# Building the slot table of a mixture-of-experts stage after four shared tiles, in place of six

## The edit

The table is built after four tiles (`TABLE`). The chunks of weights are dealt to the tiles anew: none, then 2, 2, 3, 3, 3, 3, 4, 4, 4 for tiles 0 to 9. `half_hot` is built in tiles 1 and 2, one choice each. `lane_hot` and `half_hot` now lie together in the places of three experts, with no part in `work`, and ScalarE waits for the table's matmuls before chunk 8, in place of chunk 12. On TensorE, shared tiles 4 to 7 are a loop of two tiles an iteration. The routing bias is no longer one of the 33 weight loads at the start: it is loaded after the first stage, ahead of the first rows, into scratch space.

```diff
-    r_bias = sb("r_bias", [P, NE])
...
-    spread = experts[:, 4:6, :].rearrange("p e n -> p (e n)")
-    n_half, n_lane = TOPK * NTILE * 2 * NSLOT, TOPK * NTILE * P // 2
-    half_hot = spread[:, 0:n_half].bitcast(F16).rearrange("p (c t v j) -> p c t v j", c=TOPK, t=NTILE, v=2)
...
-    lane_rest = place2(n_lane - n_here).bitcast(F16)
...
+    spread = experts[:, 3:6, :].rearrange("p e n -> p (e n)")
+    n_lane, n_tile = TOPK * NTILE * P // 2, TOPK * NTILE * 2 * NSLOT
+    lane_hot = spread[:, 0:n_lane].bitcast(F16).rearrange("p (c t l) -> p c t l", c=TOPK, t=NTILE)
+    half_hot = spread[:, n_lane:n_lane + n_tile].bitcast(F16)\
+        .rearrange("p (c t v j) -> p c t v j", c=TOPK, t=NTILE, v=2)
...
+    r_bias = place3(NE)
...
-        wload(r_bias[:, :], rbias.partition_broadcast(P))
...
+        sp.dma_start(r_bias, rbias.partition_broadcast(P)).then_inc(S["consts_loaded"], 16)
         for t in range(FIRST):
             load_rows(t, t)
...
-                ins = nc.gpsimd.tensor_scalar(lane_hot(c, t), const("iota"), r_lane[:, c, t:t + 1], None,
+                ins = nc.gpsimd.tensor_scalar(lane_hot[:, c, t, :], const("iota"), r_lane[:, c, t:t + 1], None,
                                               ALU.is_equal)
...
-                ins = pe.matmul(ps[:, 7, 0:4 * NSLOT], lane_hot(c, t),
+                ins = pe.matmul(ps[:, 7, 0:4 * NSLOT], lane_hot[:, c, t, :],
                                 half_hot[:, c, t, :, :].rearrange("p v j -> p (v j)"),
                                 start=(c == 0 and t == 0), stop=(c == TOPK - 1 and t == NTILE - 1))
         ins.then_inc(S["slot_mm"], 1)
         pe.wait_ge(S["slots_read"], 1)
 
-        for t in range(TABLE, FIRST - 1):
-            tile(t, t % 2, 0, 0)
+        with pe.Fori(TABLE // 2, FIRST // 2 - 1) as i:
+            tile(i * 2, 0, 0, 0)
+            tile(i * 2 + 1, 1, 0, 0)
+        tile(FIRST - 2, 0, 0, 0)
         tile(FIRST - 1, 1, 0, 0, True)
...
-            if n == 3 * NCHUNK:
+            if n == 2 * NCHUNK:
                 act.wait_ge(S["slot_mm"], 1)
...
-        link(v.tensor_tensor(r_z, logits[:, :, :], bc(r_bias[:, :], 1, NTILE), ALU.mult))
+        dve.wait_ge(S["consts_loaded"], 32)
+        link(v.tensor_tensor(r_z, logits[:, :, :], bc(r_bias, 1, NTILE), ALU.mult))
...
-            if t in (1, 3):
-                half_of(t // 2)
+            if t <= TOPK:
+                half_of(t - 1)
             chunks(t, 1)
             hidden(t, 1)
             hidden_low(t, 1)
-            if t in (2, 4):
-                half_rows(t // 2 - 1)
-                half_tiles(t // 2 - 1)
+            if t <= TOPK:
+                half_rows(t - 1)
+                half_tiles(t - 1)
...
-WEIGHT_DMAS = 3 + 16 + 8 + 6
-TABLE = 6
-CHUNKS_AT = (0, 0, 3, 3, 3, 3, 4, 4, 4, 4)
+WEIGHT_DMAS = 3 + 16 + 8 + 5
+TABLE = 4
+CHUNKS_AT = (0, 2, 2, 3, 3, 3, 3, 4, 4, 4)
```

More of the change, by code:

```diff
@@ L310, in program @@
         .rearrange("p (c t d) -> p c t d", c=TOPK, t=NTILE)
-    spread = experts[:, 4:6, :].rearrange("p e n -> p (e n)")
-    n_half, n_lane = TOPK * NTILE * 2 * NSLOT, TOPK * NTILE * P // 2
-    half_hot = spread[:, 0:n_half].bitcast(F16).rearrange("p (c t v j) -> p c t v j", c=TOPK, t=NTILE, v=2)
-    n_here = 2 * EW - n_half
-    lane_here = spread[:, n_half:].bitcast(F16)
-    lane_rest = place2(n_lane - n_here).bitcast(F16)
-    def lane_hot(c, t):
-        at = (c * NTILE + t) * P
-        return lane_here[:, at:at + P] if at < 2 * n_here else lane_rest[:, at - 2 * n_here:at - 2 * n_here + P]
+    spread = experts[:, 3:6, :].rearrange("p e n -> p (e n)")
[3 more added lines that the diff above has]
+        .rearrange("p (c t v j) -> p c t v j", c=TOPK, t=NTILE, v=2)
     rt = [0]
```

## The computation

```python
def _L0_ffn_ref(x, shared_gate, shared_up, shared_down, routed_gate, routed_up, routed_down, Wr, routing_bias):
    def _expert(x, wg, wu, wd):
        return jax.nn.silu(x @ wg) * (x @ wu) @ wd
    ...
    shared_out = _expert(x, shared_gate, shared_up, shared_down)
    logits = x @ Wr * routing_bias
    probs = jax.nn.sigmoid(logits)
    scores, idx = jax.lax.top_k(probs, TOPK)
    scores = scores / scores.sum(-1, keepdims=True)
    ...
    for e in range(n_exp):
        combined = combined + _expert(xf, routed_gate[e], routed_up[e], routed_down[e]) * weights[:, e:e + 1]
    return shared_out + combined.reshape(b, s, d)
x = x + _L0_ffn_ref(_layernorm(x, axis=-1), ...)
```

## Where the time went without the edit

| | before |
|---|---|
| time, median of three | 2310.86 us |
| the profiled execution's own time | 2309.54 us |
| span of its trace | 2307.7 us |
| TensorE (PE) busy | 1838.7 us, 80% |
| VectorE (DVE) busy | 1474.8 us, 64% |
| ScalarE (ACT) busy | 1100.8 us, 48% |
| GpSimd (POOL) busy | 754.3 us, 33% |
| mean granted TensorE clock | 0.897 of full speed |

### One profiled run, no edit

How to read it: one execution, slowest core, us unless ns; L and a number is a source line. 1 busy time by engine, 2 the same in 40 slices (tenths; PEclk the granted TensorE clock), 3 DMA queues, 4 the chain that set the end, 5 groups by cost and what they waited for, 6 DMA issues and landing times.

```text
span 2307.7 us, 55407 instructions
## 1 busy us (share of the span) xinstructions
PE 1838.7 (80%) x20028; PEld 1370.0 (59%) x20029; DVE 1474.8 (64%) x2810; ACT 1100.8 (48%) x2670; POOL 754.3 (33%) x849
## 2 busy tenths in 40 slices
PE   2777787777777777777777777648889999999998
PEld 1454555554554555545555555437768878888886
DVE  1687687877877878778778787747643333333346
ACT  1565555655555556555555565524443333332332
POOL 2333333332423333324233333215512232332320
PEclk8888898888978988888789888859999999999999
DMA  3100000000000000000000000003321111111143
GB/s 83 62 16 16 22 25 17 16 21 27 16 16 22 25 17 16 22 26 16 16 22 25 17 16 19 4 11 117 122 82 37 36 46 36 38 44 36 42 154 110
DMA packets 61392, 87.27 MB, mean 38 GB/s; under 512 B 7328, under 2 KB 49520, under 8 KB 61216
## 3 DMA queue, kind: packets, MB, share of 16 engines
q1 hardware_dynamic: 41232, 36.29, 5.2%
q0 software_dynamic: 10688, 33.11, 4.2%
q10 hardware_dynamic: 9296, 15.14, 2.0%
HBM read 66.16 MB, written 18.35 MB: 37 GB/s over the span
## 4 chain that ended last, share of the span: by engine, by line
PE 51%; DVE 22%; issue 13%; ACT 9%; POOL 3%; SPq 1%; DMA 1%; DVEq 0%; ACTq 0%; POOLq 0%
PE ps L1029 16%; PE ps L715 11%; PE ps L1042 8%; PE ps L723 6%; PE ps L710 5%; ACT experts L1115 3%; POOL experts L660 3%; DVE experts L1435 3%; DVE experts L1495 2%; ACT experts L1155 2%; DVE work L1417 2%; DVE experts L1453 2%; DVE experts L1461 1%; PE ps L792 1%; DVE experts L1445 1%
## 5 line engine op out<-in xcount | busy, mean ns | idle before, releaser
L1029 PE MATMUL ps<-work,experts 128*128 128x256 f16 x3888 | 446.6, 276 | 36.0 <-issue 21.4
L1029 PEld LDWEIGHTS ps<-work,experts 128*128 (+1 forms) x3888 | 378.8, 99 | 91.5 <-issue 39.4
L710 PE MATMUL ps<-cst,experts 128*128 128x128 f32 x1376 | 263.1, 341 | 123.4 <-DVE experts L1495 53.3
L710 PEld LDWEIGHTS ps<-cst,experts 128*128 128x128 f32 x1376 | 203.6, 176 | 170.2 <-issue 93.8
L1115 ACT ACTIVATE experts<-ps 128x512 f16<-128x512 f32 (+3 forms) x416 | 253.2, 647 | 81.2 <-PE ps L710 77.7
L715 PE MATMUL ps<-experts 128*128 128x512 f32 (+1 forms) x640 | 279.4, 577 | 1.4 <-ACT experts L1115 1.4
L1174 ACT ACTIVATE experts<-ps,experts 128x256 f32<-128x256 f32 x512 | 236.2, 481 | 66.0 <-DVE experts L1435 66.0
L1115 ACT ACTIVATE work<-work 128x768 f16<-128x768 f32 x108 | 91.0, 842 | 368.8 <-PE ps L1042 224.3
L589 POOL TENSOR_TENSOR experts<-experts,cst 128x128 f32<-128x128 f32 x256 | 135.0, 564 | 338.0 <-DVE experts L1445 338.0
L1042 PE MATMUL ps<-experts,work 128*128 (+3 forms) x1944 | 240.7, 275 | 2.9 <-DVE work L1710 2.9
L1115 ACT ACTIVATE work<-ps 128x128 f32<-128x128 f32 (+3 forms) x214 | 109.9, 514 | 236.9 <-PE ps L710 235.5
(11 more groups left out here) (191 smaller groups left out, 3007.3 us busy)
## 6 DMA issues: line engine op xcount, KB each, us to landing
experts<-in_ctx SPq DMA_DIRECT2D x32, 512.0 KB, 3.9
experts<-choice_out POOLq DMA_DIRECT2D x8, 1024.0 KB, 13.5
experts<-in_x SPq DMA_DIRECT2D x32, 128.0 KB, 2.3
token_in<-experts SPq DMA_DIRECT2D x32, 128.0 KB, 2.3
work<-token_in SPq DMA_DIRECT2D x32, 128.0 KB, 2.3
work<-in_L_ffn_routed_gate ACTq DMA_DIRECT2D x8, 352.0 KB, 3.0
work<-in_L_ffn_routed_up ACTq DMA_DIRECT2D x8, 352.0 KB, 3.6
out<-x_all POOLq DMA_DIRECT2D x5, 512.0 KB, 3.4
```

The lines of the kernel that those rows point to most:

```text
L710: ins = pe.transpose(bank[:, k * P:(k + 1) * P], a, ident)
L1029: ins = pe.matmul(ps[:, 1 + 3 * part + c // 2, (c % 2) * R:(c % 2 + 1) * R], experts_h[:, e, at:at + P], e_rows_t[k][:, b * DK + kk, :], s ...
```

## Timing with the edit

| | before | after |
|---|---|---|
| time, median | 2311.05 us (4 runs) | 2329.35 us (4 runs, 2328.55 to 2330.69) |
| the profiled execution's own time | 2309.54 us | 2326.99 us |
| span of its trace | 2307.7 us | 2325.2 us |
| mean granted TensorE clock | 0.897 | 0.886 |

A forecast was written before the change was run, and what follows sets the result against it. TensorE was taken as held first by GpSimd's one-hots, then by the weights' splitting. 25 us more behind the table, less 4, plus about 4, less half a microsecond: 24 us slower, 2335 us, range 2322 to 2343 us.

The forecast's parts named there:

- That GpSimd's work stays while TensorE comes earlier: At the one-hots ahead of the table: GpSimd's 64 operations stay, ending about 1642 us, some 5 us saved less 1 us.
- TensorE's arrival: Ahead of the table: TensorE is through with four tiles at about 1616 us, then stands still for about 25 us.
- The tiles behind the table: Shared tiles after the table: six in place of four, about 90 us against 65.1 us, so 25 us more work.
- the 24 us forecast: Whole kernel: 25 us more behind the table, less 4, plus about 4, less half a microsecond: 24 us slower.
- The low clock and the loop: After TensorE's wait: matmuls at a lower clock after the long idle time, and entering the loop, add about 4 us.
- The start: At the start of the kernel: the change saves half a microsecond.
- the 1 us forecast: At the one-hots: the later routing bias takes 1 us off the some 5 us saved.
- The strongest way to the other side: One-hots unhindered at 597 ns end about 1620 us; TensorE hardly waits, a few microseconds saved, 2306 us; chance of faster 0.06.

## Looking back

### Why the prediction was right

**The cause.** The kernel became 18.3 us slower (0.79%) because the table of slots needs 64 one-hot matrices that GpSimd makes one after another, and these were done at 1640.3 us of the trace in the changed kernel, against 1645.8 before. Asking for the table after four tiles made TensorE stand still for 18.95 us, where it had waited 2.27 us, and left six shared tiles behind the table in place of four. With the early table put into the old kernel (and half_hot in tiles 1 and 2, which it needs), it took 2332.78 us against 2308.58; with half of the matrices moved from GpSimd to VectorE in the changed kernel, the table started 11.6 us and the slot tiles 11.7 us earlier, and the time was 2318.30 us, 9.7 us above the kernel before on the same chip in place of 18.3.

**That GpSimd's work stays while TensorE comes earlier: right.** The prediction put the end of the one-hots at 1642 us; it was 1640.3. They began 0.3 us later and took 58.3 us in place of 64.1, so they gained 5.8 us for the 5 forecast. The reason given for this also held: an operation takes 597 ns, and the time above 64 of these (26 us before, 20 us after) passes while VectorE runs large instructions. Beside one such instruction a single GpSimd operation filled 2.4 us. The prediction said that five fit into 2.2 us beside an idle VectorE, which misreads its row: five were under way there, the first and the last in part, and 3.7 fit at 597 ns each. With seven splits of weights removed from beside them (9.5 us of VectorE) the 64 operations took 51.82 us in place of 58.30. The Trainium skill, page SBUF — State Buffer, section Who interferes with whom, has this as a rule: a VectorE instruction with both inputs in SBUF contends with a GpSimd instruction that reads SBUF. The same section calls the port pair that the two engines share an exclusive lock. The trace agrees as to which instructions do it: the splits and half_hot have two SBUF inputs, and beside an instruction with one input in PSUM GpSimd kept its pace (four operations under way in 1.85 us). It also looks like a lock and not like a mere slowing: beside a split from 1584.43 to 1586.04 us the GpSimd operation already under way ended by 1584.65 us, and the next alone filled the time to 1586.40 us. Over all the operations the hold was 0.7 us for each microsecond of splits (6.5 for 9.5).

**TensorE's arrival: missed by 5 us, without effect.** It was forecast for 1616 us with 25 us of standing still; it was 1621.4 and 18.95. The row at 1616.19 us is in fact where the old kernel resumes after a stop of 2.83 us; its four tiles were through at 1613.35, so against the row as it should be read the arrival moved by 8 us. The forecast used the old kernel's tiles 1 to 3, but two chunks now stand in tile 1, where TensorE stopped for 4.10 us and its clock fell. As the end of the one-hots sets the table, this cost nothing: with half_hot moved into the wait TensorE waited 21.35 us and the table started no sooner.

**The tiles behind the table: right in kind, 4 us too long.** Six were forecast to take about 90 us against 65.1 for four; they took 86.0. (The 15.6 us a tile of the forecast is the first of the four; they average 16.3.) The first three of them, with three chunks each, took 38.4 us, not 40.5 (1648.35 to 1686.8 us, the middle of a merged row of 72 matmuls), and the last three, with four chunks, 47.6 and not the 49.6 that the old trace had for its last three, which contain a drop of the clock (granted clock 0.95 behind the table there, 0.99 in the changed kernel). That is most of the difference between the 24 us forecast and the 18.3 measured; the one-hots, 1.5 us earlier than forecast, and the table, 0.9 us shorter, make the rest.

**The low clock and the loop: right, 3.2 us against about 4.** The table and its read took 7.95 us against 4.80, since the granted clock after the idle time was 0.58, near the lower of TensorE's two levels (1.2 of 2.4 GHz), and 1.00 before. (As its measure of the low clock the prediction took 18 matmuls in 3.29 us against half of a 4.1 us block; the next group of 18 in that trace took 2.37.) Entering the loop cost at most some tenths: the gap ahead of the next tile went from 0.41 to 0.69 us.

**The start.** The gain of half a microsecond was there (0.87 us at the first matmul) and is not to be seen in the time. The bias load held VectorE up by 0.93 us at the routing, of which 0.3 us reached the start of the one-hots, for the 1 us forecast.

**The strongest way to the other side** was that the one-hots ran unhindered at 597 ns and ended near 1620 us. They did not. Had they, the changed kernel's own rows give an estimate: TensorE through with four tiles at 1621.4 us, 4.8 us for the table at full clock and 86.0 us of tiles put the slot tiles at 1712.3 us, 3.5 us ahead of the kernel before, so that way was worth a few microseconds, as the prediction had it. With the late table the other parts of the change are a loss: all of them, put into the old kernel, took 2318.17 us against 2308.58. Of these 9.6 us the new deal of the chunks alone makes 1.2 (2311.52 against 2310.34, within noise). For the rest the traces point at half_hot of the second choice, which now stands in tile 2 ahead of an instruction that TensorE waits for (a stop of 1.59 us), and at matmuls at a lower clock; no run tests half_hot, the loop and the late bias one by one, and that stays open. The parts don't add up, 24.2 us for the early table and 9.6 for the others against 18.3 for both, for two reasons: in the changed kernel the slowness ahead of the table is hidden in the wait for GpSimd, and the stretch from the table to the slot tiles is 5 us shorter than with the early table alone (94.0 for 99.1), where 22 chunks in the old deal stood behind the table and not 21.

### What to carry to other kernels

When a point of joining is moved forward, look at each engine that it joins: the slowest of them keeps its time, and each tile taken from before the join to behind it comes on top of the end. Read how long that engine's queue is from its own first to its own last instruction, and how much of this is its own work (count times the median) and how much other engines' hold. Work that stands ahead of a fixed moment is free to be slow; work behind it is not, so an even deal of the remaining work there can give something back (5 us here, from 99.1 to 94.0, in kernels that differ in some other points too).

### What the runs showed of the hardware

- GpSimd's 128x128 fp32 to fp16 `tensor_scalar` takes 597 ns undisturbed and up to 3070 ns (3593 ns in the kernel before) beside VectorE instructions with two SBUF inputs; the same 64 of them took 64.1, 58.3 and 51.8 us according to what VectorE ran beside them.
- The hold falls on the GpSimd operation that follows the one under way: beside a split of 1.61 us one operation alone filled 1.75 us. ScalarE's work on a chunk and loads at a DMA share of 0.53 did not slow them.
- VectorE makes 32 of these matrices in one `tensor_tensor` of 4096 elements a lane in 4.42 us, for which GpSimd needs 19.1 us (32 times 597 ns) at best.
- After 19 us without a matmul, TensorE's 64 table matmuls ran at a granted clock of 0.58 and took 7.25 us; at 1.00 they take 4.38. After only 6.92 us without one they took 7.02 us.
